# Row-maximum search of an attention kernel: joins and folds of copied chunks become scans of chunk pairs

### What does this kernel compute?

```python
x  = x + attn(layernorm(x), ctx)          # below
x  = x + tanh(layernorm(x) @ W @ A1 @ A2 + bias)
# attn:
scores = einsum('bhqd,bhkd->bhqk', Q, K) * scale          # Q, K after rotary; K, V repeated over 4 heads
scores = scores + rel_pos_bias[:, clip(|i - j|, 0, 383)]
scores = where(mask, scores, -1e9)
out    = einsum('bhqk,bhkd->bhqd', softmax(scores), V) @ Wo
```

### Which lines change?

The far chunks are taken in couples: (0, 1), (2, 3), (4, 5), (6, 7), (10, 11); chunk 12 stays alone. The pieces are reordered so that the two chunks of a couple follow each other for each head. ScalarE copies the first piece of a couple as bf16 into one of 4 SBUF buffers. VectorE then runs one `tensor_tensor_scan` over the 512 columns with the second piece, still in PSUM, and the copy: the state is the larger of itself and both operands, and it starts from the last column that the head's scan before left in `best`. So the last column of `best` is the maximum over all couples; `after_search` copies it to `tops`. The joins, the folds and the reductions of single far pieces of copied chunks are gone; chunk 12 is still reduced from PSUM, and the near pieces are as before.

```diff
@@ -69,7 +69,7 @@
 A_BUFS = 3
 S_BUFS = 3
 P_BUFS = 9
-SEEN_BUFS = 2
+SEEN_BUFS = 4
 KST = 4
 PARTS = 6
 HIGHS = 4
@@ -79,8 +79,7 @@
 LOAD_TILES = LOAD // P
 LAG = 5
 ROW_BEFORE = LAG + 3
-FOLDS = 3
-LAST_STEPS = 4
+LAST_STEPS = 5
 SEEK_LAG = 3
 SPAN = ITEMS + 1
 TABLE_ITEMS = (6, 9, 12, 15)
@@ -120,11 +119,16 @@
 NEAR = [(c, r) for c in range(CHUNKS) for r in range(REP) if near_chunk(c)]
 FAR = [(c, r) for c in range(CHUNKS) for r in range(REP) if not near_chunk(c)]
 NEAR_EVERY = 2
-ALL_COPIED = 4
+
+
+
+FAR_CHUNKS = [c for c in range(CHUNKS) if not near_chunk(c)]
+COUPLES = [(FAR_CHUNKS[i], FAR_CHUNKS[i + 1]) for i in range(0, len(FAR_CHUNKS) - 1, 2)]
+ALONE = FAR_CHUNKS[2 * len(COUPLES):]
 
 
 def late_near():
-    pieces = list(FAR)
+    pieces = [(c, r) for couple in COUPLES for r in range(REP) for c in couple] + [(c, r) for c in ALONE for r in range(REP)]
     for i, piece in enumerate(reversed(NEAR)):
         pieces.insert(len(FAR) - i * NEAR_EVERY, piece)
     return pieces
@@ -150,25 +154,23 @@
 
 
 
-COPIED_CHUNKS = [[]] + [[c for c in range(CHUNKS - 1) if not near_chunk(c)]] * (GROUPS - 1)
-
 FIRST_SEEK = [{min(i for i, (c, _) in enumerate(PIECES[u]) if c * CHUNK // LOAD == l): l for l in range(LOADS)}
               for u in range(GROUPS)]
 
 
-def joined_heads(u, c):
-
-
-    return REP if COPIED_CHUNKS[u].index(c) < ALL_COPIED else REP - 1
-
-
 def pair_taken(p):
     return sum(2 if near_chunk(q * 2 // REP) else 1 for q in range(p + 1))
 
 
 def by_vector(u, i):
+    return PIECES[u][i][0] not in [first for first, _ in COUPLES]
+
+
+def copy_of(u, i):
+
     c, r = PIECES[u][i]
-    return c not in COPIED_CHUNKS[u] or r >= joined_heads(u, c)
+    other = {b: a for a, b in COUPLES}
+    return PIECES[u].index((other[c], r)) if c in other else None
 
 
 def count_read(vector):
@@ -186,8 +188,8 @@
 
 
 TAKEN, COPIED = count_read(True), count_read(False)
-JOINS = [max(0, len(chunks) - 1) for chunks in COPIED_CHUNKS]
-FOLDED = [FOLDS + 1 if chunks else 0 for chunks in COPIED_CHUNKS]
+READER = {COPIED[u][copy_of(u, i)] - 1: TAKEN[u][i] for u in range(1, GROUPS) for i in range(SEEKS)
+          if copy_of(u, i) is not None}
 
 
 ROW_SLOT = [None] + [u * TILES - ROW_BEFORE for u in range(1, GROUPS)]
@@ -204,9 +206,6 @@
 
 SEEK_AT = [None] + [seek_slots(u) for u in range(1, GROUPS)]
 
-FOLD_SLOT = [None] + [max(n for n, pieces in SEEK_AT[u].items() if any(PIECES[u][i][0] in COPIED_CHUNKS[u] for i in pieces))
-                      + 3 for u in range(1, GROUPS)]
-
 
 def by_pool(n):
     return n % 2 == 1 and n < STEPS - 1
@@ -218,7 +217,7 @@
 
 
 def steps_before(u):
-    return sum(FOLDED[:u]) + u * LAST_STEPS
+    return max(0, u * LAST_STEPS - 1)
 
 
 def after(eng, sem, value):
@@ -245,8 +244,8 @@
         self.q_seek = sb("q_seek", [P, 2, GROUPS, 2 * P], F16)
         self.table_words = sb("table_words", [P, REP * BAND_SLOTS * P], F32)
         self.table = self.table_words[:, :].rearrange("p (r n) -> p r n", r=REP)
-        self.seen_words = sb("seen_words", [P, SEEN_BUFS * REP * CHUNK // 2], F32)
-        self.seen = self.seen_words[:, :].bitcast(BF16).rearrange("p (b r n) -> p b r n", b=SEEN_BUFS, r=REP)
+        self.seen_words = sb("seen_words", [P, 4 * CHUNK], F32)
+        self.seen = self.seen_words[:, :].bitcast(BF16).rearrange("p (b n) -> p b n", n=CHUNK)
         self.best = sb("best", [P, REP, CHUNK], BF16)
         self.near_sum = sb("near_sum", [P, 2, CHUNK], BF16)
         self.tops = sb("tops", [P, GROUPS, REP, CHUNKS + 1], F32)
@@ -263,7 +262,6 @@
         self.s_out = [sem(f"s_out{i}") for i in range(PARTS)]
         self.s_copied = sem("s_copied")
         self.s_taken = sem("s_taken")
-        self.s_best = sem("s_best")
         self.s_after = sem("s_after")
         self.s_row = sem("s_row")
 
@@ -325,17 +323,10 @@
             return
         act.wait_ge(self.s_seek, sought(u, i))
         w = width(c)
-        place = COPIED_CHUNKS[u].index(c)
-        if place == 0:
-            to = self.best[:, r, :]
-            if r == 0:
-                after(act, self.s_after, steps_before(u))
-        else:
-            join = sum(JOINS[:u]) + place - 1
-            to = self.seen[:, join % SEEN_BUFS, r, 0:w]
-            if r == 0:
-                after(act, self.s_best, 2 * (join - SEEN_BUFS + 1))
-        act.activation(to, self.bank(u, i)[:, 0:w], ACT.Copy).then_inc(self.s_copied, 1)
+        n = COPIED[u][i] - 1
+        if n >= SEEN_BUFS:
+            act.wait_ge(self.s_taken, READER[n - SEEN_BUFS])
+        act.activation(self.seen[:, n % SEEN_BUFS, 0:w], self.bank(u, i)[:, 0:w], ACT.Copy).then_inc(self.s_copied, 1)
 
 
     def take(self, dve, u, i):
@@ -351,40 +342,28 @@
             dve.tensor_tensor_reduce(self.near_sum[:, n % 2, :], self.bank(u, i),
                                      self.table[:, r, (c - NEAR_AT) * CHUNK:(c - NEAR_AT + 1) * CHUNK], 1.0, LEAST, ALU.add, ALU.max,
                                      top).then_inc(self.s_taken, 1)
+        elif copy_of(u, i) is not None:
+            copy = COPIED[u][copy_of(u, i)]
+            last = [j for j in range(i) if copy_of(u, j) is not None and PIECES[u][j][1] == r]
+            dve.wait_ge(self.s_copied, copy)
+            if last:
+                dve.wait_ge(self.s_taken, TAKEN[u][last[-1]])
+            else:
+                after(dve, self.s_after, steps_before(u))
+            dve.tensor_tensor_scan(self.best[:, r, :], self.bank(u, i), self.seen[:, (copy - 1) % SEEN_BUFS, :],
+                                   self.best[:, r, CHUNK - 1:CHUNK] if last else LEAST, ALU.max, ALU.max
+                                   ).then_inc(self.s_taken, 1)
         else:
             dve.tensor_reduce(top, self.bank(u, i)[:, 0:width(c)], AX.X, ALU.max).then_inc(self.s_taken, 1)
 
 
-    def join(self, dve, u, i, half):
-        c, r = PIECES[u][i]
-        if c not in COPIED_CHUNKS[u][1:] or r != REP - 1:
-            return
-        w, rows = width(c), slice(0, 2) if half == 0 else slice(2, joined_heads(u, c))
-        n = sum(JOINS[:u]) + COPIED_CHUNKS[u].index(c) - 1
-        dve.wait_ge(self.s_copied, COPIED[u][i])
-        after(dve, self.s_best, 2 * n - 1 + half)
-        dve.tensor_tensor(self.best[:, rows, 0:w], self.best[:, rows, 0:w], self.seen[:, n % SEEN_BUFS, rows, 0:w],
-                          ALU.max).then_inc(self.s_best, 1)
-
-
-    def fold(self, dve, u, step):
-        n, w = steps_before(u), CHUNK >> (step + 1)
-        if step == 0:
-            dve.wait_ge(self.s_best, 2 * sum(JOINS[:u + 1]))
-        else:
-            dve.wait_ge(self.s_after, n + step)
-        if step < FOLDS:
-            dve.tensor_tensor(self.best[:, :, 0:w], self.best[:, :, 0:w], self.best[:, :, w:2 * w], ALU.max
-                              ).then_inc(self.s_after, 1)
-        else:
-            dve.tensor_reduce(self.tops[:, u, :, CHUNKS], self.best[:, :, 0:2 * w], AX.X, ALU.max
-                              ).then_inc(self.s_after, 1)
-
-
     def after_search(self, dve, u):
-        n = steps_before(u) + FOLDED[u]
+        n = steps_before(u)
         dve.wait_ge(self.s_taken, TAKEN[u][-1])
-        after(dve, self.s_after, n)
+        if u > 0:
+            dve.tensor_copy(self.tops[:, u, :, CHUNKS], self.best[:, :, CHUNK - 1]).then_inc(self.s_after, 1)
+            n += 1
+            dve.wait_ge(self.s_after, n)
         dve.tensor_reduce(self.top[:, 0, :], self.tops[:, u, :, :], AX.X, ALU.max).then_inc(self.s_after, 1)
         dve.wait_ge(self.s_after, n + 1)
         after(dve, self.s_row, u)
@@ -1303,13 +1282,8 @@
                     for i in SEEK_AT[u].get(n, []):
                         shared.take(dve, u, i)
 
-            def joins(n):
+            def tops(n):
                 for u in range(1, GROUPS):
-                    for half in range(2):
-                        for i in SEEK_AT[u].get(n - 1 - half, []):
-                            shared.join(dve, u, i, half)
-                    if 0 <= n - FOLD_SLOT[u] <= FOLDS:
-                        shared.fold(dve, u, n - FOLD_SLOT[u])
                     if n == ROW_SLOT[u] - 3:
                         shared.after_search(dve, u)
 
@@ -1344,7 +1318,7 @@
                     near_bias(n + LAG)
                 low_part(n + LAG - 1)
                 search(n)
-                joins(n)
+                tops(n)
                 if n % TILES == 6 and n > TILES:
                     normalise(n // TILES - 1)
                 if n == STEPS - TILES // 2:
```

### What does the profiler show before the change?

One profiled execution on the slowest core, in us unless ns is written; L12 is line 12 of the kernel. 1 busy time (PEld: TensorE's weight loads), 2 busy tenths in 40 slices (PEclk: granted clock), 3 DMA queues, 4 the chain that ended last, 5 costly groups with the idle time before them and its releaser, 6 DMA issues.

```text
span 354.6 us, 6787 instructions; the slowest of 8 cores (347.7 to 354.6 us)
## 1 busy us (share of the span) xinstructions
PE 300.4 (85%) x2536; PEld 183.7 (52%) x2536; DVE 289.1 (82%) x430; ACT 228.6 (64%) x401; POOL 200.3 (56%) x184
## 2 busy tenths in 40 slices
PE   1829999699986699998798789979977987999993
PEld 1714555355532265555455455555545554666772
DVE  3467699679999469899839989995999998788654
ACT  4355575546532399985588687659967765667764
POOL 2018799958998354463437344553744443689640
PEclk9956999989999699999989999999999999999999
DMA  6964396999968681583100049210005100000000
GB/s 166 251 181 166 106 220 173 234 268 258 278 203 177 172 175 47 119 253 91 44 18 2 1 85 289 87 48 19 1 2 170 69 3 0 2 3 2 2 2 7
DMA packets 22784, 38.95 MB, mean 110 GB/s; under 512 B 3200, under 2 KB 14336, under 8 KB 22688
## 3 DMA queue, kind: packets, MB, share of 16 engines
q1 hardware_dynamic: 22752, 38.52, 40.7%
HBM read 28.13 MB, written 5.15 MB: 94 GB/s over the span
## 4 chain that ended last, share of the span: by engine, by line
DVE 30%; PE 16%; issue 9%; ACT 6%; DMA 3%; SPq 0%; POOL 0%; ACTq 0%; DVEq 0%
DVE best L366 9%; DVE prob_lo L1298 7%; PE banks L1144 4%; PE banks L1160 4%; PE banks L1149 4%; DVE banks L1291 3%; DVE near_sum L351 3%; DMA table_words<-bias_scr 3%; DVE tops L355 3%; ACT prob L1240 3%; ACT seen_words L338 2%; PE banks L1162 2%; DVE best L377 2%; PE banks L305 1%; PE banks L1179 1%
## 5 line engine op out<-in xcount | busy, mean ns | idle before, releaser
L1381 POOL TENSOR_TENSOR prob_lo<-prob 128x512 bf16<-128x512 f32 x101 | 114.1, 1132 | 107.3 <-ACT prob L1240 107.1
L1240 ACT ACTIVATE prob<-banks 128x512 f32<-128x512 f32 x204 | 122.5, 617 | 53.4 <-PE banks L1149 31.8
L1298 DVE TENSOR_TENSOR prob_lo<-prob 128x512 bf16<-128x512 f32 x103 | 88.2, 861 | 26.8 <-ACT prob L1240 26.2
L1160 PE MATMUL banks<-values,prob 128*128 128x129 f16 x816 | 98.2, 221 | 1.4 <-DVE prob_lo L1298 0.5
L1162 PE MATMUL banks<-values,prob_lo 128*128 128x65 f16 x816 | 92.8, 193 | 0.0
L1160 PEld LDWEIGHTS banks<-values,prob 128*128 128x128 bf16 x816 | 75.8, 98 | 27.0 <-DVE prob_lo L1298 1.9
L1162 PEld LDWEIGHTS banks<-values,prob_lo 128*128 128x128 bf16 x816 | 73.7, 98 | 22.9 <-issue 0.6
L1144 PE MATMUL banks<-q_hihi,k_slot 128*128 128x512 f16 x204 | 78.4, 386 | 6.0 <-ACT prob L1240 5.0
L1149 PE MATMUL banks<-q_low,k_slot 128*128 128x512 f16 x204 | 78.3, 386 | 0.0
L305 PE MATMUL banks<-k_slot,q_seek 128*128 128x512 f16 (+1 forms) x156 | 56.9, 381 | 12.3 <-ACT seen_words L338 5.4
L338 ACT ACTIVATE seen_words<-banks 128x512 bf16<-128x512 f32 x90 | 55.8, 643 | 0.5 <-PE banks L305 0.3
(11 more groups left out here) (132 smaller groups left out, 323.2 us busy)
## 6 DMA issues: line engine op xcount, KB each, us to landing
table_words<-bias_scr SPq DMA_DIRECT2D x16, 512.0 KB, 7.7
tables<-in_cs_k SPq DMA_DIRECT2D x10, 512.0 KB, 6.5
ctxT<-in_ctxT SPq DMA_DIRECT2D x6, 512.0 KB, 9.4
k_scr<-k_slot SPq DMA_DIRECT2D x12, 256.0 KB, 5.1
k_slot<-k_scr SPq DMA_DIRECT2D x24, 128.0 KB, 3.5
k_slot<-k_scr SPq DMA_DIRECT2D x12, 256.0 KB, 4.4
k_slot<-k_slot SPq DMA_DIRECT2D x12, 128.0 KB, 3.9
k_slot<-k_slot SPq DMA_DIRECT2D x24, 64.0 KB, 4.9
```

Of the source, the lines that this page charges most:

```text
L1160: pe.matmul(acc, prob_hi[:, n % P_BUFS, rows, 1], values[:, t, u, :], start=(place == 0 and r % 2 == 0), stop=False, skip_group_check=True)
L1240: act.activation(prob[:, n % P_BUFS, :], s_ps[:, n % S_BUFS, :], ACT.Exp, scale=1.0 / SCALE).then_inc(s_exp, 1)
L1298: dve.tensor_tensor(prob_lo[:, n % P_BUFS, :], prob[:, n % P_BUFS, :], prob_hi[:, n % P_BUFS, :, 1], ALU.subtract).then_inc(s_lo, 1)
L1381: pool.tensor_tensor(prob_lo[:, n % P_BUFS, :], prob[:, n % P_BUFS, :], prob_hi[:, n % P_BUFS, :, 1], ALU.subtract).then_inc(s_plo, 1)
```

### How long did it take before?

| | |
|---|---|
| median of 3 runs | 358.01 us (355.89 to 367.27) |
| profiled execution | 356.74 us, span 354.6 us on its slowest core |
| TensorE (PE) busy | 300.4 us, 85% of the span |
| VectorE (DVE) busy | 289.1 us, 82% |
| ScalarE (ACT) busy | 228.6 us, 64% |
| GpSimd (POOL) busy | 200.3 us, 56% |
| chain that ended last | DVE 30%, PE 16%, issue 9%, ACT 6%, DMA 3% |

### What happened to the run time?

Slower: a run takes 2.0% more time than it did.

The changed kernel takes 364.83 us (median of 7 runs), the kernel before 358.01 us in the same comparison; the ratio is 1.0195, 95% interval [1.0135, 1.0254]. The time lies just above the range of the prediction and on the other side of the forecast. The medians are of all runs, while the ratios leave out runs in which the cores of a die ran longer at a lower clock, so the two can differ, and then the ratio counts.

What follows compares the result with a forecast made beforehand. VectorE and ScalarE were taken to alternate as the limit in the first 142 attend steps. About 8 us of closed VectorE gaps against 4 us of added work gave about 3.5 us faster: 354.5 us, range 344 to 364.

Steps and rivals of the forecast that it cites:

- The price of a scan: VectorE, searches: two passes' time per column, about 1.2 us a scan, 72 us for 60; at one pass 41 us.
- The added work: VectorE, three searched groups: joins, full reductions and folds removed, about 68 us; scans added, 72 us; 4 us more.
- The credit for evenness: VectorE, three searches: about 8 us of idle gaps close as scans spread over the far pieces and ScalarE has fewer copies.
- ScalarE lost 42 copies: ScalarE, searches: 42 of 102 copies of 643 ns go, 27 us less.
- The way to slower that it named: Scans hold a bank and await copies: half of 60 wait 0.3 us, 9 us, plus 4 us work: 371 us; slower overall 0.23.
- a scan at one pass: VectorE, searches: strongest way to much faster, 27 us less on VectorE until TensorE sets the pace, near 342 us.

### Why was the prediction wrong?

**Main cause.** The change is slower because it ties ScalarE's copy to VectorE's next instruction, while the copy stood behind an exponential that itself waits for VectorE (for the bias add, which puts the relative bias on the scores of a near tile), and because it gives VectorE more work at the same time. With the joins, VectorE took up a copy a step or two later; a scan needs the copy and the bank beside it at once. So the chain scan, bias add, exponential, copy, next scan closes, directly or through the search matmul that needs the copied bank, with a scan of 1.27 us in it. VectorE's idle time, which was to pay for the work, stayed, and its busy time in the searches rose from 159.7 to 169.7 us (core 0). Moving ScalarE's copies ahead of the exponential, with the same instructions on every engine, took the kernel from 364.83 to 353.69 us (0.9796 of the kernel before instead of 1.0195). The same move in the kernel before gave only 0.9934.

**The price of a scan.** The prediction took two passes' time, 1.2 us and 72 us for 60. Measured were 1274 ns (1217 for a head's first), 75.6 us. Shortened by 56 columns the scan took 1158 ns, so a column costs (1274 - 1158) / 56 = 2.07 ns, where a reduction costs (679 - 546) / 128 = 1.04 ns. The step was right in kind and 5% low. The Trainium skill (DVE: opcode table, instruction layouts, handler registers and perf-mode slots; section Datapath and trigger behaviour) says that the scan runs at half throughput; the trace agrees, 2.07 against 1.04 ns.

**The added work: a step that failed.** The forecast was that VectorE would shed 68 us and have 4 us more to do on balance. The kernel before spent 37.8 + 12.1 us on joins, 12.2 on full reductions and 7.4 on folds, 69.5 us, so what it sheds was right, and the scans add 6 us to that instead of 4. But VectorE's busy time in the searches rose by 10 us (core 0; 11 by the medians of the eight cores). The low parts `prob_lo` cost 63.8 us after 61.9, and one small operation of the row maximum 2.1 after 1.1; the prediction put such changes at nothing.

**The credit for evenness: the other step that failed.** The prediction gave 8 us for gaps on VectorE that would close when scans spread over the far pieces and ScalarE had fewer copies. VectorE's idle time in the three searches was 16.4 us before and 15.8 after (core 0), and 18.5 and 14.8 by the medians of the eight cores: less than half of the credit came. The idle time ahead of the low parts did shrink, from 15.5 to 6.1 us, but 10.3 us of new waits before scans took its place. ScalarE lost 42 copies as forecast, but waited for the bias add 37.5 us instead of 14.6. With the copies moved ahead, VectorE's idle time fell to 8.1 us: the credited 8 us were there, behind an order that the prediction had not followed through the queues.

**The way to slower that it named.** It priced a scan that holds its bank and waits for its copy at 30 waits of 0.3 us, 9 us, and 4 us of work, 371 us, as the less likely case. The kind of wait was right: on core 0 there were 12 waits before scans of 0.3 to 1.6 us, 10.3 us in all, 11 of them ended by a copy. That the sum is so close is partly luck, as they were fewer and longer, and VectorE's idle time as a whole did not rise while its work rose by 10 us and not 4. The link that makes the waits long, the bias add ahead of the exponential, was not in it. With that link cut, by sending the bias add to a spare buffer, the waits before scans fell from 10.3 to 1.5 us.

**Work and order together.** Neither alone explains the loss. With the scan replaced by an operation of one pass (685 + 81 ns) and the order untouched, the kernel took 343.97 us, near the 342 us that the prediction gave for a scan at one pass. With scans shortened to 456 columns, 68.7 us in all and about the work that they replaced, it took 361.2 us and was still 0.6% slower than the kernel before. A shorter scan or another order each shortens the chain; the order alone, with no instruction left out, gives back the whole loss and more.

**What stays open.** With ScalarE's copies ahead of the exponential, VectorE's busy time in the searches also fell from 169.7 to 162.8 us with the same instructions, and the same move in the kernel before lowered it about as much, so this part is not peculiar to scans. The traces of core 0 point to GpSimd: of the 74 `prob_lo` of VectorE in the searches none that ran without a GpSimd instruction beside it took over 693 ns, and the number that took over 900 ns fell from 24 to 17. No run varied that overlap alone, so it is not shown as the cause.

### What carries over to other kernels?

When a deferred read (copy, then join later) is turned into one that needs the copy at once, follow the new wait through every in-order queue: what stands ahead of the copy on its engine, and does that wait for the reader's engine? If so the loop is as long as all its members together, and moving the copy ahead may be worth more than the work that the change was to save. Here the sign was that ScalarE had 42 of 102 copies fewer, and VectorE's idle time still hardly moved on core 0.

### What did the hardware show that was not expected?

A scan that starts from a value in SBUF took 1274 ns, one that starts from a constant 1217 ns, with the same 512 columns: 57 ns more. At 456 columns it is 1158 and 1100 ns. The scans varied little, from 1251 to 1283 ns over 48 of them, where the joins that they replaced took 410 to 1531 ns (two widths, median 804):

```profile
L353 DVE TENSOR_TENSOR_SCAN best<-banks,best,seen_words x48: 1251/1272/1283, 130.9 to 290.3; 128x512 bf16<-128x512 f32 x48
```
```profile
L366 DVE TENSOR_TENSOR best<-best,seen_words x54: 410/804/1531, 129.7 to 284.4; 128x1024 bf16<-128x1024 bf16 x36, 128x512 bf16<-128x512 bf16 x18
```

The joins read both inputs from SBUF, most of them while GpSimd worked beside them; the 13 without a GpSimd instruction beside them took 410 to 419 ns (512 columns) or 678 to 681 (1024). The scan reads one input from PSUM, and 49 of the 60 had GpSimd beside them. The Trainium skill (SBUF — State Buffer, section Who interferes with whom) says that a VectorE instruction with two SBUF inputs contends with a GpSimd instruction that reads SBUF, and one with at most one SBUF input outside the 2-port modes does not. The spread of the two rows agrees, and so does the bias add, which took 733 or 747 ns in the mean with one input in PSUM and 974 or 1221 ns with both in SBUF.
